# Reordering the opening of an attention kernel on three engines, and moving the rounding of weights on ScalarE

### What does this kernel compute?

```python
x = x + 0.5 * ffn(layernorm(x))        # silu(x Wg) * (x Wu), then Wd; int8 weights, 128 -> 384 -> 128
x = x + attn(layernorm(x))             # see below
x = x + 0.5 * ffn(layernorm(x))

# attn, x is (8, 512, 128) f32; 16 heads of 64
xn  = (x - mean) / sqrt(var + 1e-5) * gamma + beta
q, k, v = split(xn @ w_qkv.T)
sim = where(j > i, -max, (q * 64**-0.5) @ k.T)      # causal
sim = sim - max(sim)
out = softmax(sim) @ v
return out @ w_out.T + b_out
```

### What does the change do?

In the opening, TensorE projects the queries of pair 1 right behind its keys and computes score step 2 after both. VectorE takes the reciprocals of step 0 one on each side of the last maximum of step 1, and both before it copies the keys. It also scales the probabilities of step 2 itself, with its own semaphore; GpSimd scales steps 0 and 1 only, so its count of later steps is one lower. In rounds 0 and 2, ScalarE rounds the weights before it copies the queries and not after.

```diff
+        first_probs_ready = sem("first_probs_ready")
...
-            for s in range(3):
+            for s in range(2):
                 normalise(s)
...
+                if n in (0, 2):
+                    qk_weights_hi({0: 2, 2: 3}[n])
                 if n + 2 < PAIRS:
                     copy_queries(n + 2)
-                if n in (0, 2):
-                    qk_weights_hi({0: 2, 2: 3}[n])
...
+            def first_normalise(h):
+                dve.wait_ge(recips_ready, 2 * 2 + h + 1)
+                cols = prob[h][:, 2, block_cols(2, 0)]
+                dve.tensor_scalar(cols, cols, stat(rrec, 2, 0, h), 1.0, ALU.mult, ALU.mult).then_inc(first_probs_ready, 1)
...
             maxima(1, 0)
+            recips(0, 0)
             maxima(1, 1)
-            recips(0, 0)
+            recips(0, 1)
             dve.wait_ge(early_k_done, 3)
             dve.tensor_copy(k_sb[1][:, :], b_o[:, :]).then_inc(early_k_ready, 1)
-            recips(0, 1)
             maxima(2, 0)
             recips(1, 0)
             maxima(2, 1)
             recips(1, 1)
             recips(2, 0)
+            first_normalise(0)
             recips(2, 1)
+            first_normalise(1)
...
                 for h in range(2):
-                    pe.wait_ge(probs_ready, 2 * s + h + 1)
+                    if s == 2:
+                        pe.wait_ge(first_probs_ready, h + 1)
+                    else:
+                        pe.wait_ge(probs_ready, 2 * (s if s < 2 else s - 1) + h + 1)
...
             project(1, 1, b_o).then_inc(early_k_done, 1)
-            scores(2)
             pe.wait_ge(early_v_ready, 2)
             project(1, 0, b_x).then_inc(early_q_done, 1)
+            scores(2)
```

### What does the profiler show before the change?

How to read it: one execution, slowest core, us unless ns; L and a number is a source line. 1 busy time by engine, 2 the same in 40 slices (tenths; PEclk the granted TensorE clock), 3 DMA queues, 4 the chain that set the end, 5 groups by cost and what they waited for, 6 DMA issues and landing times.

```text
span 106.8 us, 2733 instructions; the slowest of 8 cores (106.1 to 106.8 us)
## 1 busy us (share of the span) xinstructions
PE 100.6 (94%) x998; PEld 73.5 (69%) x998; DVE 75.9 (71%) x284; ACT 70.0 (66%) x205; POOL 48.2 (45%) x91
## 2 busy tenths in 40 slices
PE   4999979999999989999998999999999999999990
PEld 1358746542858867885886788588687687876890
DVE  0386575496797789679778977977995788268651
ACT  5116914679869459776946986696696688582630
POOL 6326025639909543920864193077049045622000
DMA  2889930000000000000000000000000000000002
GB/s 49 196 280 203 275 152 0 0 3 0 9 0 3 6 0 0 0 6 0 0 6 0 3 0 0 6 0 0 6 0 0 3 6 0 0 6 0 0 0 98
DMA packets 2317, 3.52 MB, mean 33 GB/s; under 512 B 384, under 2 KB 1408, under 8 KB 2304
## 3 DMA queue, kind: packets, MB, share of 16 engines
q1 hardware_dynamic: 2304, 3.34, 11.2%
HBM read 3.08 MB, written 0.26 MB: 31 GB/s over the span
## 4 chain that ended last, share of the span: by engine, by line
PE 80%; DVE 9%; POOL 6%; issue 1%; ACT 1%; DVEq 0%; ACTq 0%; POOLq 0%
PE bank L805 17%; PE bank L748 16%; PE bank L764 8%; PE bank L822 6%; PE bank L638 5%; PE bank L651 5%; PE bank L627 5%; PE bank L691 4%; POOL prob L283 4%; PE bank L629 3%; PE bank L628 3%; DVE pt L537 2%; DVE bank L526 2%; PE bank L633 2%; PE bank L726 2%; PE bank L723 2%
## 5 line engine op out<-in xcount | busy, mean ns | idle before, releaser
L283 POOL TENSOR_SCALAR prob<-prob,rrec 128x128 f32<-128x128 f32 (+2 forms) x64 | 32.9, 536 | 31.2 <-DVE rrec L532 31.2
L353 ACT ACTIVATE prob<-bank,negm 128x128 f32<-128x128 f32 (+2 forms) x64 | 32.9, 532 | 8.8 <-DVE negm L526 8.8
L526 DVE CUSTOM_DVE_ANT_0 bank<-bank,mask 128x128 f32<-128x128 f32 (+2 forms) x64 | 29.6, 516 | 2.5 <-PE bank L748 2.4
L748 PE MATMUL bank<-k,q 64*128 64x128 f32 (+3 forms) x128 | 20.0, 445 | 0.8 <-DVE pt L537 0.8
L805 PEld LDWEIGHTS bank<-pt,v 128*64 128x64 f32 x288 | 16.2, 137 | 5.3 <-issue 3.8
L805 PE MATMUL bank<-pt,v 128*64 128x128 f32 (+1 forms) x288 | 19.4, 288 | 0.1
L537 DVE COPY pt<-bank 128x384 f32<-128x384 f32 (+1 forms) x24 | 13.4, 600 | 5.3 <-PE bank L764 5.1
L748 PEld LDWEIGHTS bank<-k,q 64*128 64x128 f32 x128 | 10.9, 186 | 5.1 <-issue 4.5
L764 PEld LDWEIGHTS bank<-ident,prob 64*128 64x128 f32 x320 | 11.1, 139 | 4.0 <-issue 2.7
L353 ACT ACTIVATION_READ_ACCUMULATOR prob<-bank,negm 128x1 f32 x64 | 13.5, 210 | 0.0
L764 PE MATMUL bank<-ident,prob 64*128 64x64 f32 x320 | 12.7, 226 | 0.1
(11 more groups left out here) (72 smaller groups left out, 127.6 us busy)
## 6 DMA issues: line engine op xcount, KB each, us to landing
wqk<-w_qk SPq DMA_DIRECT2D x4, 256.0 KB, 7.1
wffn_i<-w_ffn SPq DMA_DIRECT2D x3, 192.0 KB, 5.0
wv<-w_v SPq DMA_DIRECT2D x2, 256.0 KB, 7.1
wo<-w_o SPq DMA_DIRECT2D x1, 512.0 KB, 8.7
xres<-x SPq DMA_DIRECT2D x2, 128.0 KB, 3.1
out<-xres SPq DMA_DIRECT2D x2, 128.0 KB, 1.7
bout<-b_out SPq DMA_DIRECT2D x1, 128.0 KB, 8.1
vec<-vectors SPq DMA_DIRECT2D x1, 1.0 KB, 5.7
```

The source lines that it names most:

```text
L283: last = pool.tensor_scalar(cols, cols, stat(rrec, s, i, h), 1.0, ALU.mult, ALU.mult)
L353: last = act.activation(prob[h][:, s % SLOTS, cols], b_s[s % SLOTS][h][:, cols], ACT.Exp, bias=stat(negm, s, i, h), scale=-1.0, accum_out= ...
L526: last = dve.tensor_tensor_reduce(tile, tile, mask[:, SEQ - P * (q + 1):], scale=-1.0, scalar=-MASKED, op0=ALU.add, op1=ALU.min, accum_out ...
L748: last = pe.matmul(b_s[s % SLOTS][h][:, block_cols(s, i)], q_sb[n % 2][half(h), q * P:(q + 1) * P], k_sb[n % 2][half(h), 0:(q + 1) * P], s ...
```

### How long did it take before?

| | |
|---|---|
| time, median of 3 runs (lowest to highest) | 108.62 us (108.59 to 108.75) |
| span of the profiled execution, slowest core | 106.8 us (all cores 106.1 to 106.8) |
| PE busy | 100.6 us, 94% |
| DVE, ACT, POOL busy | 75.9, 70.0, 48.2 us |
| chain that ended last | PE 80%, DVE 9%, POOL 6% |
| granted TensorE clock | 1.000 on seven cores, 0.998 on one |

### What did the forecast say?

TensorE was taken to set the pace from the first score steps until the closing layers. The opening's 0.2 us plus 0.8 us for two turns, 1.0 us off 108.62, gave 107.6 us, range 107.2 to 108.1.

### Did it help?

The kernel now needs 1.1% less time.

The changed kernel takes 107.53 us, median of 4 runs (107.40 to 107.57), against 108.63 us (108.59 to 108.75) for the kernel before: 1.10 us less, ratio 0.9893, 95% interval 0.9879 to 0.9907, wholly below 1. Three executions at a lower granted clock are left out of the ratios and ranges in this document, two of 116.8 us with the opening alone and one of 113.9 us of the kernel before. The profiled execution took 107.40 us with a span of 105.6 us; the granted clock is between 0.997 and 1.000 on all cores.

What follows compares the result with a forecast made beforehand.

Steps and rivals of the forecast that it cites:

- The mechanism at the turns: First and third turns: rounding after the query copy delays ScalarE's copy of turned probabilities; next score step starts 0.39 us late.
- The size at the turns: First and third turns between rounds: rounding fits into ScalarE's 1.44 us wait, gaining about 0.4 us each, 0.8 us for two.
- The opening: Last six transposes of the opening: TensorE's 0.20 us wait for GpSimd's scaling goes; gain 0.2 us, at most 0.4.
- the hand-over of two operations to VectorE: Opening: with GpSimd's start some 0.65 us earlier, it frees GpSimd by 26.7 us; VectorE's scalings end near 27.5 us.
- The query projection ahead of the third score step: Opening: does not bring the exponentials forward, ScalarE being busy from 22.0 us; transposes still start at 26.70 us.
- The other side: Opening: VectorE's scalings delay its first copy over a microsecond, eating the 0.8 us; about 108.9 us; slower given 0.04.
- The gain reached the end: After the turns: TensorE is full, so the 0.8 us gained at two turns should reach the kernel's end.
- The three terms: Opening 0.2 us and two turns of about 0.4 us each, 1.0 us in sum.

### Why was the prediction right, and which terms were mis-sized?

**Main cause.** Nearly all of the gain of 1.10 us comes from the order of two operations on ScalarE at the end of rounds 0 and 2. Before, ScalarE waited 1.44 us for the query projection, copied the queries, rounded weights for 0.62 us and only then copied its half of the first turned probabilities; the kernel lets TensorE write the next scores into a bank only when both engines have copied their halves. With the rounding ahead of the query copy it falls into the idle time. With this edit alone the kernel took 107.71 us against 108.73 us on the same chip, 1.02 us less; with everything but this edit it took 108.64 us, 0.09 us less, which the times cannot tell from nothing (interval of the ratio 0.9980 to 1.0002). The two add up to 1.11 us.

**The mechanism at the turns was right.** The prediction said that ScalarE's late copy, not VectorE's, whose name the profile gives to the wait, delays the scores. In the kernel before, ScalarE's copies at the first turn start at 37.43 us and VectorE's at 36.94 us; after, they start together at 36.57 us. The turn in the kernel before (start us, us, engine, line, operation):

```profile
36.31 1.47 PE L764 MATMUL bank<-ident,prob 64*128 64x64 f32 x40
...
36.94 1.66 DVE L537 COPY pt<-bank 128x384 f32<-128x384 f32 x3 [0.46 <-PE bank L764]
37.43 1.35 ACT L360 ACTIVATE pt<-bank 128x384 f32<-128x384 f32 x3
```

With the rounding placed between ScalarE's first and second copy, the first score step starts on time and the second waits 0.28 us for ScalarE: the wait follows ScalarE's copy.

**The size at the turns was too small.** The step was "about 0.4 us per turn, 0.8 us for two", read from the 0.39 us of idle time ahead of the score matmuls. Measured from start to start, a turn costs 1.86 us with the rounding in the way (36.31 to 38.17 us) and 1.37 us without (35.94 to 37.31 us): 0.49 us. Over all cores it is 1.85 to 1.92 us before and 1.37 to 1.39 us after, at the third turn as at the first. The idle time misses the 0.1 us by which the first score matmul, when nothing holds it, begins ahead of the end that the profile gives to the last transposes, a modelled one (37.31 us against 35.94 + 1.47 = 37.41 us). Over the two turns that is 0.98 us where 0.8 us was forecast.

**The opening was too large.** The step was "gain 0.2 us, at most 0.4": the wait of 0.20 us for GpSimd would go and leave nothing. It went, but the next score step starts only 0.13 us sooner after the first transpose (1.62 us against 1.75 us; about 0.10 us sooner on the other cores), with a new gap of 0.16 us ahead of it. That step also needs ScalarE's copy of the first turned probabilities, which stands behind ScalarE's copies of two value tiles and begins 0.81 us after the first transpose whatever the scaling does. With GpSimd scaling all three steps again and VectorE's first copy free 0.2 us earlier, the score step started 1.68 us behind the first transpose, no sooner. In the changed kernel the weight load of that step starts 0.22 us behind the end of ScalarE's first copy (27.26 + 0.56 = 27.82 to 28.04 us), the same distance as at the delayed turn of the kernel before (37.43 + 0.48 = 37.91 to 38.13 us). That points to ScalarE's copy as what is left; no run moved that copy in the opening, so its worth is not measured.

**VectorE's scaling was not needed.** The prediction counted the hand-over of two operations to VectorE as part of the gain. With GpSimd keeping them, 107.64 us and 107.53 us are not to be told apart (ratios 0.9896 and 0.9893, each with 0.0014 on both sides), and the transposes had no gap either. GpSimd starts 3.29 us ahead of the first transpose now (23.16 to 26.45 us) and did 2.64 us ahead before (24.06 to 26.70 us); these 0.65 us, from the reciprocal placed ahead of the last maximum, are enough: with GpSimd keeping all eight operations its lead was 3.28 us (23.49 to 26.77 us). The query projection ahead of the third score step was expected to bring nothing by itself, as ScalarE is busy until its copy of the queries; that copy stands 1.73 us ahead of the first transpose in both kernels (24.72 to 26.45 us after, 24.97 to 26.70 us before). No run moved the projection alone.

**The other side did not come.** The warned-of delay of VectorE's first copy by its own scalings was 0.2 us (it starts 0.83 us behind the first transpose, where it was 0.63 us before), not over a microsecond, and ScalarE's copy was as late anyway.

**The gain reached the end.** TensorE is full after each turn, so nothing gave the time back: from the first transpose of the opening to the start of the last piece of the chain it is 77.57 us before (26.70 to 104.27 us) and 76.47 us after (26.45 to 102.92 us), as much as the 1.10 us of the times. The last pieces of the two chains (start us, us, what), before and after:

```profile
104.27 0.42 DVE xres L481
```

```profile
102.92 0.42 DVE xres L482
```

The three terms, 0.13 and twice 0.49, make 1.11 us. That the forecast of 107.6 us came within 0.07 us of 107.53 us is in part luck: one term was 0.07 us too large and the other 0.18 us too small.

### What carries over to other kernels?

When a bank is freed by two engines that each copy half of it, read both engines' copies against the work that comes before them: the one named in the wait need not be the late one. A filler operation belongs in front of an engine's wait, where the idle time is, and not between that wait and the work another engine stands still for. Size such a gain from start to start against a turn of the same loop without the delay, not from the idle time shown, which here hid 0.1 us of overlap per turn.

### What did the runs show of the hardware that was not expected?

VectorE's scalings and GpSimd's additions, all of them from SBUF to SBUF, run slower side by side. GpSimd's two bias additions took 1.66 us (0.85 us each) in the changed kernel, where the scalings run beside them; they took 1.41 us (0.72 us each) before and 1.42 us with GpSimd scaling all steps, where VectorE scales nothing beside them. On cores 0, 3 and 5 it is 0.84 to 0.87 us each after and 0.72 to 0.73 us before. Of the kernel before (start us, us, engine, line, operation):

```profile
28.13 1.41 POOL L290 TENSOR_TENSOR xres<-xres,bout 128x256 f32<-128x256 f32 x2
```

VectorE's two equal scalings of 128x384 took 0.42 us and 0.66 us, on all cores alike. Neither ran undisturbed. The first began while GpSimd's last scaling was running and ended 0.22 us behind it (25.64 + 0.69 = 26.33, and 26.13 + 0.42 = 26.55 us); the second began during the first addition and ended 0.22 us behind it (26.29 + 0.85 = 27.14, and 26.70 + 0.66 = 27.36 us). The Trainium skill, "SBUF — State Buffer", section "Who interferes with whom", says that VectorE in a two-port mode, which `tensor_scalar` can enter, contends with GpSimd for a pair of ports that they share: whichever is issued first has the pair for its whole instruction, and the other is blocked meanwhile. The rows fit that, as if each scaling had waited for the GpSimd operation before it; no run here shows in which mode the scalings ran, and none took the additions away to measure a scaling undisturbed.
